# A four-layer graph network: the own products of layer 2 moved ahead inside TensorE's step, with two edits to the starts of layers 0 and 3

**Trace summary.** The page is one execution under the profiler, slowest core; times in us unless marked ns, Lnnn a source line. Parts: engine busy times, 40 slices in busy tenths (PEclk is TensorE's granted clock), DMA queues, the critical chain, the costliest instruction groups (busy, mean ns, idle before and its releaser), DMA issues. The chain is left out here.

```text
span 4722.6 us, 90136 instructions
## 1 busy us (share of the span) xinstructions
PE 4413.9 (93%) x21114; PEld 3442.3 (73%) x21114; DVE 3984.7 (84%) x12084; ACT 2635.3 (56%) x6042; POOL 3105.5 (66%) x3736
## 2 busy tenths in 40 slices
PE   6999998769999999999987999999969999999998
PEld 4666664438888888888866777777746666688887
DVE  4677778988999999999974888988867777888887
ACT  2787886544555555555553777777741111255554
POOL 4555552227777777777746888888746666588887
PEclk8999997559999999999997999999989999999999
DMA  5977777983444444444445899999855555788885
GB/s 156 244 219 223 222 219 247 296 251 106 153 152 152 148 149 152 152 152 147 150 155 161 274 275 274 277 274 274 259 158 175 175 175 175 228 260 261 263 261 173
DMA packets 911651, 970.50 MB, mean 206 GB/s; under 512 B 104938, under 2 KB 867672, under 8 KB 911306
## 3 DMA queue, kind: packets, MB, share of 16 engines
q1 hardware_dynamic: 501268, 472.10, 34.2%
q10 hardware_dynamic: 327254, 315.21, 19.6%
q0 software_dynamic: 82784, 179.41, 13.2%
HBM read 654.95 MB, written 363.57 MB: 216 GB/s over the span
## 5 line engine op out<-in xcount | busy, mean ns | idle before, releaser
L601 POOL DMA_INDIRECT layer_xg<-in_x,edge_rows x392 | 387.2, 988 | 332.7 <-PE layer_t_ps L647 240.8
L936 POOL DMA_INDIRECT nodes_near_rows<-x_d,nodes_cur x392 | 418.1, 1067 | 238.1 <-POOL nodes_cur L931 169.8
L1669 POOL DMA_INDIRECT layer_xg<-x_d,edge_rows x392 | 377.6, 963 | 211.3 <-PE layer_x_ps L1742 139.5
L1244 POOL DMA_INDIRECT nodes_near_rows<-hh_d,source_row x392 | 396.0, 1010 | 128.2 <-issue 84.7
L1059 PE MATMUL nodes_h_ps<-w_h,nodes_x2T 128*128 128x272 f32 x1568 | 392.2, 393 | 8.1 <-ACT nodes_x2T L1136 8.1
L1817 ACT ACTIVATE layer_xT<-layer_x_ps 128x512 f32<-128x512 f32 x196 | 117.0, 597 | 495.5 <-PE layer_x_ps L1742 446.2
L680 PE MATMUL layer_agg<-layer_msg,layer_hot 128*128 128x264 f32 x784 | 313.1, 539 | 65.8 <-issue 65.8
L1069 PE MATMUL nodes_hid_ps<-nodes_zT,w_a 128*128 128x256 f32 x1568 | 372.3, 380 | 0.7 <-ACT nodes_zT L1143 0.7
L662 PE MATMUL layer_kv_ps<-w_kv,layer_xT 128*128 128x512 f32 x784 | 371.2, 596 | 0.9 <-DVE layer_made L806 0.9
L1049 PE MATMUL nodes_out_ps<-w_b,nodes_hid 128*128 128x256 f32 x1568 | 371.1, 380 | 0.6 <-ACT nodes_hid L1128 0.5
L1757 PE MATMUL layer_kv_ps<-w_kv,layer_xT 128*128 128x512 f32 x784 | 370.4, 595 | 0.0
(11 more groups left out here) (241 smaller groups left out, 12724.1 us busy)
## 6 DMA issues: line engine op xcount, KB each, us to landing
layer_msg<-msg_d SPq DMA_DIRECT2D x784, 132.0 KB, 3.3
nodes_xin<-x_d SPq DMA_DIRECT2D x392, 256.0 KB
hh_d<-nodes_hh ACTq DMA_DIRECT2D x196, 264.0 KB
x_d<-layer_y ACTq DMA_DIRECT2D x196, 256.0 KB
x_d<-nodes_x2b ACTq DMA_DIRECT2D x196, 256.0 KB
nodes_hin<-hh_d SPq DMA_DIRECT2D x196, 256.0 KB
x_d<-nodes_x ACTq DMA_DIRECT2D x196, 256.0 KB
layer_xin<-x_d SPq DMA_DIRECT2D x196, 256.0 KB
```

What stands on the lines that cost most here:

```text
L601: gp.indirect_dma_start(out=xg[:, c % 8, k, :], out_offset=None, in_=x, in_offset=bass.IndirectOffsetOnAxis(ap=edge_rows[:, c, k:k + 1], a ...
L936: gp.indirect_dma_start(out=near_rows[:, r, h, :], out_offset=None, in_=x1_d, in_offset=bass.IndirectOffsetOnAxis(ap=cur[:, r, h:h + 1], a ...
L1244: gp.indirect_dma_start(out=near_rows[:, u % NR, h, :], out_offset=None, in_=hh_d, in_offset=bass.IndirectOffsetOnAxis(ap=source_row[:, 2 ...
L1669: gp.indirect_dma_start(out=xg[:, c % 8, k, :], out_offset=None, in_=x3_d, in_offset=bass.IndirectOffsetOnAxis(ap=edge_rows[:, c, k:k + 1] ...
```

**Starting point.**

| | us |
|---|---|
| median of 3 runs | 4683.01 |
| lowest, highest | 4680.12, 4685.71 |
| the profiled execution | 4724.27 |
| its span in the profile | 4722.6 |

**Reference program.**

```python
def _gat_block(x, src, dst, W, att_src, att_dst, bias, ln_w, ln_b):   # 8 heads of 32
    h = (x @ W).reshape(n, H, C)
    a_src = jnp.einsum('nhc,hc->nh', h, att_src)
    a_dst = jnp.einsum('nhc,hc->nh', h, att_dst)
    e = a_src[src] + a_dst[dst]
    e = jnp.where(e > 0, e, NEG_SLOPE * e)
    m = jax.ops.segment_max(e, dst, num_segments=n)
    ex = jnp.exp(e - m[dst])
    denom = jax.ops.segment_sum(ex, dst, num_segments=n)
    alpha = ex / denom[dst]
    out = jax.ops.segment_sum(h[src] * alpha[..., None], dst, num_segments=n).reshape(n, H * C) + bias
    ...  # layer norm of out + x
src = jnp.concatenate([edge_index[0], loop])    # 25,000 edges and one self loop a node
dst = jnp.concatenate([edge_index[1], loop])
...
x = _layernorm(x + _L0_gnn_ref(...)); x = _layernorm(x + _L1_gnn_ref(...))
x = _layernorm(x + _L2_gnn_ref(...)); x = _layernorm(x + _L3_gnn_ref(...))
```

**Change tried.** In nodes2 TensorE forms the own products of a unit behind the transposes of the same step, not at its end; for the first unit of each group of eight they stay at the end. ScalarE copies own_first ahead of its two copies out of work_ps, not behind them. In layer 0 the four gathers of the edge lists go ahead of chunk 7's rows, not of chunk 4's. In layer 3 the loads of e rows 2 to 7 wait until the chunk two before has been transposed.

```diff
--- before.py
+++ after.py
@@ -589,7 +589,7 @@
             @blk.gpsimd
             def _(gp):
                 for c in range(EC):
-                    if c == 4:
+                    if c == 7:
                         gp.wait_ge(first_in, 2 * 16)
                         for k in range(4):
                             gp.indirect_dma_start(out=wrow[:, k, :], out_offset=None, in_=edge_pairs[:, :],
@@ -1293,6 +1293,17 @@
 
             @blk.tensor
             def _(pe):
+                def own_product(u):
+                    pe.wait_ge(first_copied, u // GU + 1)
+                    if u >= 1:
+                        pe.wait_ge(own_done, u)
+                    for h in range(2):
+                        w = (2 * u + h) % (2 * GU)
+                        last = nc.tensor.matmul(own_ps[:, w * H:(w + 1) * H], hot[:, u % HOT, h, :],
+                                                head_columns(own_first[:, u // GU % 2, :], of_group(u // GU))[:, w, :],
+                                                start=True, stop=True)
+                    last.then_inc(own_summed, 1)
+
                 def body(s, at):
                     g = at(11)
                     if g is not None and g % GU == 0:
@@ -1319,6 +1330,9 @@
                             for j in range(KC):
                                 last = nc.tensor.transpose(work_ps[:, (2 + j) * P:(3 + j) * P], attr[:, e % 4, j * P:(j + 1) * P], ident[:, :])
                         last.then_inc(both_turned, 1)
+                    u = at(15)
+                    if u is not None and u % GU:
+                        own_product(u)
                     u = at(18)
                     if u is not None:
                         to = agg[u % 4]
@@ -1356,16 +1370,8 @@
                         nc.tensor.transpose(share_ps[:, 0:n], share[0:n, 0, :], ident[0:n, 0:n])
                         nc.tensor.transpose(own_ps[:, P:P + n], share[0:n, 1, :], ident[0:n, 0:n]).then_inc(share_turned, 1)
                     u = at(15)
-                    if u is not None:
-                        pe.wait_ge(first_copied, u // GU + 1)
-                        if u >= 1:
-                            pe.wait_ge(own_done, u)
-                        for h in range(2):
-                            w = (2 * u + h) % (2 * GU)
-                            last = nc.tensor.matmul(own_ps[:, w * H:(w + 1) * H], hot[:, u % HOT, h, :],
-                                                    head_columns(own_first[:, u // GU % 2, :], of_group(u // GU))[:, w, :],
-                                                    start=True, stop=True)
-                        last.then_inc(own_summed, 1)
+                    if u is not None and u % GU == 0:
+                        own_product(u)
                 run_units(UNITS, 18, body)
 
             @blk.vector
@@ -1551,6 +1557,14 @@
                             last = nc.scalar.activation(x3[:, u % 4, h, :], outer_rows[:, u % 4, h, :], ACT.Identity,
                                                         bias=shift[:, b, 1, h:h + 1], scale=rstd[:, b, 1, h:h + 1])
                         last.then_inc(outer_normed, 1)
+                    g = at(15)
+                    if g is not None and g % GU == 0:
+                        g //= GU
+                        n = of_group(g) * H
+                        act.wait_ge(share_turned, g + 1)
+                        if g >= 2:
+                            act.wait_ge(own_summed, GU * (g - 1))
+                        nc.scalar.activation(own_first[:, g % 2, 0:n], own_ps[:, P:P + n], ACT.Copy, scale=-1.0 / BIG).then_inc(first_copied, 1)
                     u, e, k = at(2), at(2 + LATER), s - 2
                     if u is not None or e is not None:
                         act.wait_ge(e_done, k + 1)
@@ -1578,14 +1592,6 @@
                         n = of_group(g) * H
                         act.wait_ge(less_ready, g + 1)
                         nc.scalar.activation(score_ps[0:n, 0:2 * P], score_ps[0:n, 0:2 * P], ACT.Exp).then_inc(exped, 1)
-                    g = at(15)
-                    if g is not None and g % GU == 0:
-                        g //= GU
-                        n = of_group(g) * H
-                        act.wait_ge(share_turned, g + 1)
-                        if g >= 2:
-                            act.wait_ge(own_summed, GU * (g - 1))
-                        nc.scalar.activation(own_first[:, g % 2, 0:n], own_ps[:, P:P + n], ACT.Copy, scale=-1.0 / BIG).then_inc(first_copied, 1)
                     if at(19) is not None or at(22) is not None:
                         b, of = two_norms(s, at(19), at(22))
                         act.wait_ge(logged, s - 18)
@@ -1705,6 +1711,8 @@
                     c = at(0)
                     if had(c, 8):
                         sp.wait_ge(joined, num(c) - 7)
+                    elif had(c, 2):
+                        sp.wait_ge(turned, num(c) - 1)
                     sp.dma_start(e_row[:, ring(c, 8), :], e_rows[:, bass.ds(num(c), 1), :].rearrange("p c w -> p (c w)"))\
                       .then_inc(e_in[ring(c, 8)], 16)
```

**Predicted.** The prediction took TensorE to bound the second nodes stage, with one hole per step waiting on ScalarE's copy of work_ps. Its sum was 4683 + 59 - 19 = 4723 us; it forecast 4722 us, range 4685 to 4762.

**Outcome.** The edit cost 0.73% of the run time.

The changed kernel takes 4718.06 us (median of 4 runs, 4716.63 to 4719.96) against 4684.36 us (4680.12 to 4689.0) for the kernel before on the same chips: ratio 1.0073, 95% interval 1.006 to 1.0085. It is slower by 34 us, 0.7%; 4722 us had been forecast.

The account below looks back on a forecast made before the run.

Parts of the forecast that it names:

- The own products are nearly free at the end and cost a slot behind the transposes: Second nodes stage, TensorE: four small matmuls leave the hole and take their own slot, 147 steps at 0.4 us, +59 us.
- A lower clock: TensorE: a lower granted clock from the added pauses would push the time above the sum; no size given.
- The earlier copy to own_first: Second nodes stage, ScalarE: copying sooner shortens TensorE's 1.57 us wait by 0.5 to 1.1 us, 24 times, about -19 us.
- The edits to the starts of layers 0 and 3: Layers 0 and 3: the edits reach only the first chunks, counted as zero, give or take 4 us.
- VectorE gets its own products earlier, and that buys nothing: Second nodes stage: VectorE gets own products earlier, but TensorE never waits for it, so no gain.
- If ScalarE, behind VectorE, set when work_ps comes free: Second nodes stage, rival: earlier products shorten ScalarE's chain behind VectorE; with the group's gain 4655 us; faster given 0.13.

**Why the prediction was right, and where its sum was made of the wrong parts.**

The main cause of the 34 us: the change took the own products out of a hole in TensorE's step that nothing else fills. After its last products into work_ps (a PSUM bank that it fills twice in a step), TensorE can't write there again until ScalarE has copied them, 0.55 us later. Before, the four small matmuls of a unit ran in that hole. Behind the transposes they take 0.44 us of their own and the hole is idle: plain steps went from 4.39 to 4.83 us. With this move alone the kernel took 4739.4 us, 56 us more than before. That the slot was free before and is paid now was shown by leaving out half of the products in both places: at the end of the step the plain steps stayed at 4.39 us, behind the transposes they fell from 4.83 to 4.61 us.

Point by point, the steps of the prediction in italics and in short words (nodes2 takes one unit a step, in groups of eight units):

- *The own products are nearly free at the end and cost a slot behind the transposes, in 6 steps of 8, 147 times 0.4 us, +59 us.* The mechanism and the total hold (56 us measured with this move alone). The count does not. Of the eight steps of a group four lost 0.44 us; a fifth lost 0.14 us, as it had lasted 4.69 us before; the one with the scores lost nothing, as said, but because its products had been paid for at the end too (half of them left out there took 0.22 us off it); and the two around the group's first unit together won 0.24 us. That is 1.7 us in a group and 40 us in all, 19 us less than forecast. The term that the sum lacked is the clock: with the move alone 15 of the 21 groups looked at, not 7, ran some 3.4 us at a granted clock of 0.5, 1.7 us longer each, 15 us more. A lower clock had been named only as what might push above the sum. The total came out close because two errors of nearly the same size cancelled, and that was luck.
- *The earlier copy to own_first, 0.5 to 1.1 us in 24 groups, gives back 19 us.* With the copy moved alone the kernel took 4662.9 us, 21 us less. Here too the sum had other parts: TensorE's pause shrank by 0.53 us (1.57 to 1.04), 13 us with its neighbour step, the low end of what was said, since ScalarE is still busy with norm copies when the transposes of the shares end; the other 8 us came from the lower clock, which went from 7 groups to one. In the whole change, where ScalarE is free sooner, the pause is 0.37 us; but most of that is not the copy's doing, as with the products moved and the copy left in its place it was 0.65 us. On top of the move the copy took only 0.27 us off a group (39.82 to 39.55 us), 6 us in all; the groups at the lower clock, down from 15 to 9, gave more.
- *The edits to the starts of layers 0 and 3 count as zero, give or take 4 us.* With them alone the kernel took 4679.7 us, ratio 0.9992 (0.9982 to 1.0002). They can't be told from zero.
- *VectorE gets its own products earlier, and that buys nothing, since TensorE never waits for it.* In plain steps so. But in the group's second unit the move made a new wait of TensorE on VectorE: the products wait until VectorE has read those of the first unit, 0.38 us, in 22 groups, 8.5 us of idle time. This was overlooked. It follows the first pause within 1.5 us. With the second unit's products also left at the end the kernel took 4681.7 us, 36 us less than the change: 18 us (24 x 0.75) for the slot and the wait, and 15 us because no group fell to the lower clock.
- *If ScalarE, behind VectorE, set when work_ps comes free, the time would end at 4655 us.* It does not in plain steps: after the change ScalarE stood idle 1.08 us before the copy, waiting for TensorE, and the hole kept its length. It was close before, though: ScalarE came out of its norm copies 0.06 us behind the end of TensorE's products.

The three parts, each measured alone, add: +56 - 21 - 4 = +31 us, and the change measured +34 us, where the forecast was +39 us. Within the changed kernel the longer steps make 34 us of nodes2 (39.55 against 38.13 us in a group) and the lower clock 5 us, with 9 groups in place of 7.

**What to carry to other kernels.**

An engine that hands a buffer over and must have it back leaves a hole in its own queue; find the work that sits in that hole before moving anything out of it, as its cost does not show until it has left. Put work that needs nothing from the other engine right behind the handing over, and check by halving it: if the step keeps its length, the slot is free. Where the clock falls behind some repetitions of a short pause, count those at the lower clock in both traces, since one pause more or less can be worth more than its length.

**What was not expected of the hardware.**

- The granted clock of TensorE falls to 0.5 for about 3.4 us behind some groups' pauses and not behind others with the same instructions. Each fall costs 1.4 to 1.7 us. The pauses are those ahead of the own products of the group's first and second unit, usual length:

| kernel | pauses at the group's start, us | of 21 groups at the lower clock |
|---|---|---|
| before | 1.57 | 7 |
| before, half of the own products left out | 1.53 | 2 |
| ScalarE's earlier copy alone | 1.04 (1.30 in the group that fell) | 1 |
| own products moved alone | 0.65 and 0.38 | 15 |
| the whole change | 0.37 and 0.38 | 9 |
| the whole change, half of the own products left out | 0.37 and 0.24 | 0 |
| the whole change, second unit's products at the end | 0.37 | 0 |

Small differences in a pause go with large ones in the number of falls. Why one group falls and the next, of the same shape, does not was not found.

- Leaving a hole of 0.56 us in every plain step did not bring the clock down: with that hole in place and one pause less at the group's start all 21 groups ran at 1.00.
